# First attention with value products in two halves, two value-sum buffers and another unit order; local attention with joint mask and maxima

### Which function is being tuned?

```python
# first attention: n=2, s=1024, d=128, H=16, DH=8
attn = jnp.einsum('nqhd,nkhd->nqkh', q, k) * scale
attn = jax.nn.softmax(attn, axis=-2)
z = jnp.einsum('nqkh,nkhd->nqhd', attn, v).reshape(n, s, d)
return x + jnp.einsum('nqd,de->nqe', z, Wout)
...
# local attention, twice: a query sees its window and the one before
sim = jnp.einsum('bhwid,bhwjd->bhwij', bq, bk)
sim = jnp.where(mask, -jnp.finfo(sim.dtype).max, sim)
attn = jax.nn.softmax(sim, axis=-1)
out = jnp.einsum('bhwij,bhwjd->bhwid', attn, bv)
```

### What was edited?

The value products of a block run as two calls of 256 queries each, one in each of two slots, with the ring of exponentials at 12 tiles. `oT` has two buffers, and `z` stands later in the order. Unit order: both halves of pair 0, then the other pairs' first halves, then their second halves; the second query half of pair 0 is made at slot 3, not 16, and the strips of pair 1 are all issued by SyncE. In the local layers the mask of both groups of four heads is added by one instruction, and their maxima are taken by one.

```diff
-        PROBS = 10
+        PROBS = 12
-        oT = rb("a_oT", [P, BANK])
+        oT = [rb(f"a_oT{i}", [P, BANK]) for i in range(2)]
...
-        UNITS = [(pair, half) for half in range(HALVES) for pair in range(NP)]
+        UNITS = [(0, 0), (0, 1)] + [(pair, half) for half in range(HALVES) for pair in range(1, NP)]
+        FIRST_HALF = UNITS.index((NP - 1, 0))
-        LATE_QUERIES = 16
+        LATE_QUERIES = 3
...
-            at(later, PER * (u + 1) + LEAD + 5, "z", u)
+            at(later, PER * (u + 1) + LEAD + PVLAG + (PER if u < len(UNITS) - 2 else 4 if u < len(UNITS) - 1 else 0), "z", u)
...
-        over = PER * NP + LEAD + 8
+        over = PER * (FIRST_HALF + 2) + LEAD + PVLAG + 3
...
-            def values(c):
+            def values(c, part):
                 u, k0 = divmod(c, ROUNDS_PV)
+                cols = slice(part * (BANK // 2), (part + 1) * (BANK // 2))
                 pe.wait_ge(a_oT, u)
...
-                    mm(bank[7][row:row + DH0 + 1, :], vaug[b][:, kt, UNITS[u][0] * UH + hh, :], probs[t % PROBS][:, :],
-                       start=(k0 == 0), stop=(k0 == ROUNDS_PV - 1)).then_inc(a_pv, 1)
+                    done = mm(bank[7][row:row + DH0 + 1, cols], vaug[b][:, kt, UNITS[u][0] * UH + hh, :],
+                              probs[t % PROBS][:, cols], start=(k0 == 0 and part == 0),
+                              stop=(k0 == ROUNDS_PV - 1 and part == 1))
+                    if part:
+                        done.then_inc(a_pv, 1)
...
-                c, odd = divmod(slot - LEAD - PVLAG, 2)
-                if not odd and 0 <= c < len(UNITS) * ROUNDS_PV:
-                    values(c)
+                c, part = divmod(slot - LEAD - PVLAG, 2)
+                if 0 <= c < len(UNITS) * ROUNDS_PV:
+                    values(c, part)
...
-                    if use == ("v", 0, 0):
-                        strips(ac, act.dma_start, 1, 0)
...
-                    if u:
-                        ac.wait_ge(a_later, lturn["z", u - 1] + 1)
-                    act.copy(oT[:, :], bank[7]).then_inc(a_oT, 1)
+                    if u >= 2:
+                        ac.wait_ge(a_later, lturn["z", u - 2] + 1)
+                    act.copy(oT[u % 2][:, :], bank[7]).then_inc(a_oT, 1)
...
-            strips(sp, sync.dma_start, 1, 1)
-            for g in range(2, NP):
+            for g in range(1, NP):
...
-        pp = [[rb(f"b_p{hp}{i}", [P, H1 // 2, SPAN]) for i in range(2)] for hp in range(2)]
+        both = [rb(f"b_p{i}", [P, 2, H1 // 2, SPAN]) for i in range(2)]
+        pp = [[both[i][:, hp, :, :] for i in range(2)] for hp in range(2)]
...
-                    vec.tensor_tensor(pp[hp][n % 2][:, :, :], bank[hp].rearrange("p (a k) -> p a k", k=SPAN),
-                                      local_mask[:, 0 if TILES[n][2] else 1, :, :], ALU.add).then_inc(b_masked, 1)
+                mask = local_mask[:, 0 if TILES[n][2] else 1, :, :].rearrange("p a k -> p (a k)")
+                vec.tensor_tensor(both[n % 2][:, :, :, :].rearrange("p b a k -> p b (a k)"), psum[:, 0:2, :],
+                                  mask.unsqueeze(1).to_broadcast([P, 2, H1 // 2 * SPAN]), ALU.add).then_inc(b_masked, 1)
...
-                for hp in range(2):
-                    dv.wait_ge(b_masked, 2 * n + hp + 1)
-                    vec.reduce_max(mx8[:, hp, :], pp[hp][n % 2][:, :, :], AXX).then_inc(v_own, dv.up())
+                dv.wait_ge(b_masked, n + 1)
+                vec.reduce_max(mxl[n % 2][:, :], both[n % 2][:, :, :, :].rearrange("p b a k -> p (b a) k"),
+                               AXX).then_inc(v_own, dv.up())
```

### Where does the old version spend its time?

One profiled execution on the slowest core, in us unless ns is written; L12 is line 12 of the kernel. 1 busy time (PEld: TensorE's weight loads), 2 busy tenths in 40 slices (PEclk: granted clock), 3 DMA queues, 4 the chain that ended last, 5 costly groups with the idle time before them and its releaser, 6 DMA issues.

```text
span 531.5 us, 9901 instructions; the slowest of 8 cores (524.7 to 531.5 us)
## 1 busy us (share of the span) xinstructions
PE 459.1 (86%) x3524; PEld 280.7 (53%) x3524; DVE 388.7 (73%) x805; ACT 363.7 (68%) x833; POOL 195.7 (37%) x227
## 2 busy tenths in 40 slices
PE   4789999999998999998868798998898876888996
PEld 2253444444444444433334576666676665766995
DVE  3858776767768776760399899989999988567542
ACT  3347776767765776777238799999999898355551
POOL 7300000001103111100299888878877773312000
PEclk9869998989988998999599999999999999799999
DMA  5122253310000000000011111023333300000000
GB/s 129 41 50 51 49 134 104 109 82 1 0 1 1 1 1 1 2 0 1 15 44 41 27 26 27 20 44 120 106 105 105 105 22 5 7 6 1 2 7 5
DMA packets 23713, 21.25 MB, mean 40 GB/s; under 512 B 10020, under 2 KB 18896, under 8 KB 23280
## 3 DMA queue, kind: packets, MB, share of 16 engines
q1 hardware_dynamic: 23136, 20.22, 14.5%
q10 hardware_dynamic: 528, 0.39, 0.3%
HBM read 12.74 MB, written 0.13 MB: 24 GB/s over the span
## 4 chain that ended last, share of the span: by engine, by line
PE 45%; DVE 26%; DMA 12%; issue 8%; ACT 5%; SPq 2%; POOL 1%; ACTq 1%; POOLq 0%; DVEq 0%
PE psum L283 13%; DMA f_h<-x 10%; PE psum L310 10%; PE psum L293 4%; DVE a_mx L503 4%; PE psum L379 3%; DVE b_t L994 3%; DVE b_p L1050 3%; ACT a_p L413 2%; DVE b_pT L1042 2%; DVE b_t L996 2%; DVE b_t L995 2%; DVE b_ss L1003 2%; PE psum L1514 2%; PE psum L360 1%
## 5 line engine op out<-in xcount | busy, mean ns | idle before, releaser
L503 DVE TENSOR_REDUCE a_mx<-psum 128x1 f32<-128x1024 f32 x128 | 151.2, 1220 | 57.7 <-PE psum L310 57.5
L413 ACT ACTIVATE a_p<-psum 128x512 f32<-128x512 f32 x256 | 134.4, 604 | 66.2 <-PE psum L293 66.2
L293 PE MATMUL psum<-a_shifted,a_k 64*128 64x512 f32 x256 | 98.2, 473 | 2.3 <-ACT a_p L413 2.3
L310 PE MATMUL psum<-a_k,a_q 64*128 64x512 f32 x256 | 86.0, 458 | 5.3 <-DMA a_q<-a_hi 2.9
L310 PEld LDWEIGHTS psum<-a_k,a_q 64*128 64x128 f32 x256 | 43.8, 200 | 71.2 <-DVE a_mx L503 45.7
L283 PE MATMUL psum<-a_p,a_v 128*9 128x512 f32 x512 | 72.1, 639 | 6.6 <-ACT a_oT L449 6.6
L553 POOL CAST a_nmax<-a_mx 128x8 fp32r<-128x8 f32 x16 | 3.1, 196 | 180.5 <-DVE a_mx L503 180.5
L921 ACT ACTIVATE b_p<-b_p,b_mx,b_ss 128x128 f32<-128x128 f32 x128 | 61.4, 481 | 1.1 <-DVE b_mx L1063 0.9
L293 PEld LDWEIGHTS psum<-a_shifted,a_k 64*128 64x128 f32 x256 | 43.6, 194 | 31.9 <-ACT a_p L413 26.3
L1188 POOL TENSOR_TENSOR b_ss<-b_ss,minus_half 128x16 f32<-128x16 f32 x16 | 46.6, 2911 | 2.3 <-DVE b_ss L1011 1.5
L1176 POOL TENSOR_TENSOR b_r<-b_t 128x512 f32<-128x512 f32 x32 | 40.7, 1275 | 6.2 <-DVE b_t L996 6.2
(11 more groups left out here) (215 smaller groups left out, 923.3 us busy)
## 6 DMA issues: line engine op xcount, KB each, us to landing
b_va<-b_v SPq DMA_DIRECT2D x30, 128.0 KB, 2.4
b_rot<-in_c_rot SPq DMA_DIRECT2D x2, 1024.0 KB, 9.0
b_kT<-in_fc_w SPq DMA_DIRECT2D x8, 256.0 KB, 3.1
b_wqkv<-in_wqkv SPq DMA_DIRECT2D x2, 768.0 KB
b_rot<-in_c_rope SPq DMA_DIRECT2D x1, 1024.0 KB, 6.1
a_k<-a_hi SPq DMA_DIRECT2D x28, 32.0 KB
a_q<-a_hi SPq DMA_DIRECT2D x24, 32.0 KB
b_wqkv<-in_proj_w SPq DMA_DIRECT2D x3, 256.0 KB, 3.5
```

Source lines behind the costliest of these rows:

```text
L293: mm(out, krows[g][rows, kt * P:(kt + 1) * P], shifted[u % 2][rows, :], start=True, stop=True).then_inc(a_soon, 1)
L310: done = mm(out[i], qrows[g][rows, q0:q0 + P], krows[g][rows, i * BANK:(i + 1) * BANK], start=True, stop=True)
L413: act.activation(probs[t % PROBS][:, :], out, ACTF.Exp, scale=1.0 / float(DH0) ** 0.5).then_inc(a_act, 1)
L503: vec.reduce_max(mx[u % 2][:, qt, hh:hh + 1], psum[:, 2 * (k % 2):2 * (k % 2) + 2, :].rearrange("p a k -> p (a k)"), AXX).then_inc(a_dve, 1)
```

### What were the times without the change?

| | |
|---|---|
| time, median of 3 runs (lowest to highest) | 529.64 us (529.41 to 530.2) |
| profiled execution: its time, span of its slowest core | 533.32 us, 531.5 us |
| busy, whole span: PE, DVE, ACT, POOL | 86%, 73%, 68%, 37% |
| PE busy, 40 to 60 us; 180 to 200 us | 19.16 us; 18.80 us |
| granted clock, 20 to 40 us; 100 to 120 us; 180 to 200 us | 0.66; 0.91; 1.00 |
| DVE busy, 300 to 340 us; 340 to 380 us | 36.31 us; 37.64 us |
| maximum over 1024 columns (L503), mean; exponentials of 512 columns (L413), mean | 1220 ns; 604 ns |
| first attention; local layers | to about 259 us; about 260 to 475 us |

### What happened to the run time?

The edit saved 4.3% of the run time.

The changed kernel takes 0.9572 of the time before (95% interval 0.9518 to 0.9626), about 507 us, 22.7 us less. Its first four executions took 505.17 to 539.65 us (median 514.0), two later ones 508.69 and 508.8; the two of 519.34 and 539.65 us had one die at a lower clock than the other, and such executions are in no ratio here and in no median of the experiments. The profiled execution took 505.17 us, with a span of 503.4 us on its slowest core.

The account below looks back on a forecast made before the run. TensorE was taken to bound the first attention (busy about 94%), VectorE the local layers. Start 4, steady state 1, clock 2 and local layers 2 sum to 9 us less, 520.5 us, range 513 to 529.

Parts of the forecast that it names:

- Net about 1 us less: First attention, steady state: second calls cost 7.7 us, shorter waits for a maximum and a bank copy return slightly more.
- the term of 7.7 us: First attention, steady state: doubling the calls of value products adds 0.12 us of fixed cost 64 times, 7.7 us in all.
- two waits at a unit's end: First attention: value sums' 6.2 us wait for a late maximum goes, and some 3 of 6.1 us for bank 7's copy.
- The fixed cost of a second call: First attention: of a block's 0.97 us, 0.12 us was estimated as fixed for eight starts, paid again by a second block.
- The start: Start of first attention: the 3.09 us wait for a_q goes, with about 1 us of slow restart, 4 us less.
- The clock: First attention: a lower-clock block (1.79 against 0.97 us) comes in about five units; one or two fewer, 2 us less.
- The local layers: Local layers: one mask and one maximum for two save 0.13 us each, only the mask's on the chain; 2 us less.

### Why the change gained more than predicted

The prediction was 520.5 us, 9 us less, in a range from 513 to 529; measured was a ratio of 0.9572, about 507 us. The main cause of the gain is that value products of 0.98 us in every second slot became half blocks of 0.55 us in every slot. With them ScalarE and VectorE keep running through the slots, and TensorE hardly ever waits for a score bank. That alone, put into the kernel before, gives a ratio of 0.9668 (514.48 us) and brings a unit from 13.23 to 12.23 us; taken back alone out of the changed kernel it costs about 11 us by the ratios (0.978 against 0.9572).

- *The step that failed: "Net about 1 us less" in the steady state,* and in it the term of 7.7 us for the second start of each of 64 blocks, set against nothing but two waits at a unit's end (about 9 us). The 0.12 us of a start, which no row showed beforehand, came out (two half blocks of 0.55 against 0.98 us). What the sum lacked is a wait that the half blocks take away: the pair of slots took 2.60 us where the scores of two slots (0.66 us each) and a block (0.98 us) make 2.30. Those 0.30 us in 64 pairs are 19 us, and less the 7.7 us they leave some 11.5; measured were 0.73 us in each of 16 units, 11.7. With what the two waits brought, a unit went from 13.23 to 11.95 us, 1.28 in each of 16 units, 20.5 us in place of 1 (the predicted terms make 1.5).
- *Where that wait stands in the trace.* In the kernel before, ScalarE and VectorE had stood idle for 0.82 and 1.12 us behind the block, so ScalarE emptied its banks late, and the fourth transposed score tile of a pair waited for one of three banks, 55 times from 60 to 250 us. TensorE had been taken as the bound because it was busy 94% of the time; but these waits were booked as busy, since another product still ran. They showed in the idle time of the weight loads (23.0 us behind ScalarE's exponentials, now 3.9) and of VectorE (45.6 us behind TensorE's scores, now 23.5). From 60 to 220 us the same wait of the weight loads was 16.9 us with whole blocks in the changed kernel, 15.6 with both halves in one slot, and 0.4 with the half blocks spread in the kernel before. The Trainium skill, "Perfetto Trace Analysis", section "Identifying the Most-Contended Engine", warns that matmul busy time is no good measure of how close TensorE is to its roofline. This trace agrees: from 40 to 160 us busy rose from 113.36 to 118.88 us, by 5%, while the unit became 10% shorter.
- *The fixed cost of a second call* was sized well where other work lies between the halves (1.10 against 0.98 us), but it is no cost of the call: with both halves in one slot a block took 0.99 us, and the kernel a ratio of 0.9814, as slow as with whole blocks (0.978). The Trainium skill, "Perfetto Trace Analysis", section "Matmuls", calls larger products more efficient where possible; one behind the other, sixteen small ones took 0.99 us here and eight large ones 0.97 to 0.98, and spread out the smaller ones won.
- *The two waits at a unit's end* were rightly seen, rightly placed and, with whole blocks, rightly sized: with the second buffer and the later value sums in place and the blocks whole a unit took 12.68 instead of 13.23 us, 8.8 us in 16 units against some 9 predicted. Part of them goes with the half blocks already: with one buffer and the early value sums put back beside spread half blocks a unit took 12.23 instead of 11.95 us, 4.5 us in all.
- *The start* was right in mechanism, and the 4 us predicted for it are at the upper end. The first block of value products came 2.3 to 4.5 us earlier on cores 0, 1, 2 and 5 (4.7 us from slowest core to slowest core), but not by the order alone: with the old order put back alone the kernel waited 3.51 us for the transfer again, the first block came 0.9 to 3.3 us later than in the changed kernel, and the whole took 1.8 us more by the ratios (0.9606 against 0.9572, with intervals that overlap).
- *The clock* was right in direction, with a somewhat small size. In the kernel before, the slowest core had four units of 14.3 us instead of 13.2, each with a block at the lower of the two levels (granted 0.50 to 0.58; 1.55 to 1.82 instead of 0.97 us), right behind value sums, and a fifth such block in the unit of the norms of the first half. After, one unit of 13.4 instead of 11.95 us is left, behind those norms (granted 0.53 from 169.4 to 172.5 us). That is 4 x 1.1 - 1.5, some 3 us, where 2 were predicted. In the profiled execution of each of the five kernels with spread half blocks no unit ahead of those norms was slow on any core; in each of the three with whole blocks, or both halves in one slot, one or two were on six of eight cores. So the spread goes with it; why the clock fell is open.
- *The local layers* were put too high: 2 us predicted, no gain measured that stands out of the noise (0.9528 with two instructions each, 0.9572 with one). The mask was on the chain as said, but its saving of 0.13 us was taken from the durations of single instructions, which overlap where two stand back to back. On the chain two masks took 1.15 us and the joint one takes 1.09, and a tile's period fell by the same 0.06 us, from 11.39 to 11.33: some 1 us in 16 tiles. Tiles late in the layers vary from 9.9 to 13.6 us, which hides it.

Start, units and clock make 4.7 + 20.5 + 3 = 28.2 of the 29.7 us by which the last value sums come earlier (256.62 to 226.88 us). The program behind them took 2.5 us longer in the profiled execution (from their end 273.0 us before, 275.5 after), with a granted clock of 0.87 from 420 to 460 us. What held the clock down there was not tried. Nor was a fourth score bank, which would part the wait for banks from the starving of the other two engines.

### What carries over to other kernels?

Before calling TensorE the bound, add up what one period should take from the durations of its parts at full clock, and compare with the period measured (2.30 against 2.60 us here), for "busy" hides a product that waits while another runs. Where the two differ, the idle time of the weight loads and of the engines that TensorE feeds says who waits for whom; where they agree, such idle time costs nothing (the loads of the other scores still stand idle for 41.7 us after the change, from 60 to 230 us, and the slot is the sum of its parts). In this kernel, with three engines of like load on few buffers, the order of the work counted for more than its amount: a long piece that no other engine waited for was better cut and spread over the slots, though each cut cost 0.12 us. And what a joined instruction saves is read from start to start on the engine, not from the sum of durations: 0.06 us here, where the durations promised 0.15.

### What did the runs show of the hardware?

- Eight products of 512 columns took 0.97 to 0.98 us, sixteen of 256 columns 0.99 back to back; standing apart, a group of eight of 256 took 0.55.
- Two VectorE instructions over 512 columns took 1.15 us from the first start to the next instruction's start with the source in PSUM (mask), and 1.31 us with it in SBUF (maxima, at 308.39 us of the kernel before); one over 1024 took 1.09 and 1.24 (at 288.46 us of the changed kernel). The sums of the profiled durations fell by 0.15 and 0.14 us, twice as much or more, since neighbours overlap in the profile. The Trainium skill, "Perfetto Trace Analysis", section "Optimizing Scalar/DVE Operations", gives an overhead of about 60 ns an instruction on SBUF and 125 on PSUM, and about twice as much in profiled latency; here one instruction less saved 0.07 us on SBUF and 0.06 on PSUM.
- Units with a drop to the lower clock (14.3 against 13.2 us on the slowest core of the kernel before, granted 0.50 to 0.58 in the block) came ahead of the norms on six of eight cores where the value products stood in one stretch, and on none where they were spread over the slots.
